# Attention and MoE layer: hidden activations kept in PSUM, router weights from Silu values, second batch's norms reordered

**Profile.** One profiled execution on the slowest core, in us unless ns is written; L12 is line 12 of the kernel. 1 busy time (PEld: TensorE's weight loads), 2 busy tenths in 40 slices (PEclk: granted clock), 3 DMA queues, 4 the chain that ended last, 5 costly groups with the idle time before them and its releaser, 6 DMA issues.

```text
span 86.4 us, 1262 instructions
## 1 busy us (share of the span) xinstructions
PE 73.5 (85%) x366; PEld 54.1 (63%) x366; DVE 65.2 (75%) x156; ACT 52.8 (61%) x114; POOL 40.6 (47%) x42
## 2 busy tenths in 40 slices
PE   4997999964989694099969996999999997999970
PEld 2254469953479492077646664688787884888960
DVE  2595898689573400297999999998999999993580
ACT  4264988732590507999707774799964998682000
POOL 5258555423416600003999959000792394709200
PEclk9999999999999999958999999999999999999999
DMA  0868599998000000000000068910000000000004
GB/s 23 248 160 241 127 342 351 333 331 263 4 0 0 0 0 4 0 0 0 0 0 0 15 152 301 342 55 0 0 0 0 0 0 0 0 4 8 0 0 121
DMA packets 9234, 7.40 MB, mean 86 GB/s; under 512 B 696, under 2 KB 7308, under 8 KB 9228
## 3 DMA queue, kind: packets, MB, share of 16 engines
q1 hardware_dynamic: 8700, 7.06, 27.0%
q10 hardware_dynamic: 528, 0.26, 1.0%
HBM read 7.04 MB, written 0.28 MB: 85 GB/s over the span
## 4 chain that ended last, share of the span: by engine, by line
PE 42%; DVE 26%; POOL 10%; ACT 7%; issue 7%; DMA 3%; SPq 0%; DVEq 0%; ACTq 0%; POOLq 0%
PE bank L914 10%; DVE hidl L715 9%; PE bank L910 9%; PE bank L911 8%; PE bank L972 4%; PE bank L819 4%; DMA xs<-in_x_dram 3%; PE bank L781 3%; POOL pT L328 3%; POOL rstd L295 3%; ACT probs L446 2%; PE bank L842 2%; POOL w1l L274 2%; POOL rstd L261 2%; ACT hidh L453 1%
## 5 line engine op out<-in xcount | busy, mean ns | idle before, releaser
L715 DVE TENSOR_TENSOR hidl<-probs,hidh 128x512 fp32r<-128x512 f32 x28 | 29.1, 1077 | 0.8 <-ACT hidh L453 0.7
L446 ACT ACTIVATE probs<-bank,const_cols 128x512 f32<-128x512 f32 x32 | 21.9, 698 | 8.3 <-DVE hidl L715 7.9
L274 POOL TENSOR_TENSOR w1l<-w1s,w1h 128x512 fp32r<-128x512 f32 x8 | 11.7, 1467 | 14.8 <-DVE hidl L715 10.8
L453 ACT CAST hidh<-probs 128x512 fp32r<-128x512 f32 x26 | 16.2, 625 | 0.9 <-PE bank L914 0.9
L914 PE MATMUL bank<-n2l,w1h 128*128 128x512 f32 (+1 forms) x38 | 14.0, 370 | 1.2 <-DVE n2l L618 1.2
L910 PE MATMUL bank<-n2h,w1h 128*128 128x512 f32 (+1 forms) x38 | 14.2, 375 | 0.5 <-POOL w1l L274 0.5
L328 POOL TENSOR_TENSOR pT<-pT 128x512 f32<-128x512 f32 x5 | 7.9, 1573 | 13.9 <-DVE pT L726 13.7
L910 PE MATMUL bank<-hidh,w2h 128*128 128x512 f32 x28 | 11.5, 412 | 3.2 <-DVE hidh L709 3.2
L911 PE MATMUL bank<-n2h,w1l 128*128 128x512 f32 (+1 forms) x38 | 13.8, 364 | 0.0
L914 PE MATMUL bank<-hidl,w2h 128*128 128x512 f32 x28 | 12.1, 431 | 1.5 <-DVE hidl L715 1.4
L911 PE MATMUL bank<-hidh,w2l 128*128 128x512 f32 x28 | 11.3, 404 | 0.0
(11 more groups left out here) (116 smaller groups left out, 107.4 us busy)
## 6 DMA issues: line engine op xcount, KB each, us to landing
w1s<-in_L_ffn_w_dram SPq DMA_DIRECT2D x8, 256.0 KB, 6.1
w2s<-in_L_ffn_w_dram SPq DMA_DIRECT2D x8, 256.0 KB, 6.1
weight_all<-weight_rows SPq DMA_DIRECT2D x7, 256.0 KB, 5.0
kv<-in_ctx_dram ACTq DMA_DIRECT2D x1, 256.0 KB, 2.9
xs<-in_x_dram SPq DMA_DIRECT2D x2, 128.0 KB, 3.0
kv<-in_ctx_dram SPq DMA_DIRECT2D x1, 256.0 KB, 3.5
out_dram<-result SPq DMA_DIRECT2D x2, 128.0 KB, 1.9
mixw<-in_L_ffn_mix_w_dram SPq DMA_DIRECT2D x1, 64.0 KB, 1.8
```

Source lines behind the costliest of these rows:

```text
L274: nc.gpsimd.tensor_tensor(w1l[:, e], w1s[:, e], w1h[:, e].bitcast(F32), ALU.subtract).then_inc(w1l_ready, 1)
L446: nc.scalar.activation(hid[:, n % H_BUFS], chunk_ps(n)[:], ACT.Silu, bias=const_cols[:, n:n + 1]).then_inc(hid_ready, 1)
L453: nc.scalar.copy(hidh[:, n % H_BUFS], hid[:, n % H_BUFS]).then_inc(hidh_ready, 1)
L715: nc.vector.tensor_tensor(hidl[:, n % H_BUFS], hid[:, n % H_BUFS], hidh[:, n % H_BUFS].bitcast(F32), ALU.subtract).then_inc(hidl_ready, 1)
```

**Starting point.**

- median of 3 runs: 88.62 us (88.44 to 89.17)
- the profiled execution: 88.48 us, span 86.4 us
- TensorE (PE) busy: 73.5 us, 85%
- VectorE (DVE) busy: 65.2 us, 75%
- ScalarE (ACT) busy: 52.8 us, 61%
- GpSimd (POOL) busy: 40.6 us, 47%
- chain that ended last: PE 42%, DVE 26%, POOL 10%, ACT 7%, issue 7%, DMA 3%

**Task.**

```python
# attention: q = layernorm(x), k = v = ctx, scores scaled per key
qk = jnp.einsum('bsd,btd->bst', q, k)
scaled_qk = qk * scale[:, None, :]
x = x + jnp.einsum('bst,btv->bsv', softmax(scaled_qk), v)
x1 = x; x = layernorm(x)                       # input of the FFN layer
n = layer_norm(x, g1, be1)
x = x + n + (n @ mix_w + mix_b)
res = x
flat = layer_norm(x, g2, be2).reshape(-1, D)
probs = jax.nn.softmax(flat @ router_w, axis=-1)
topw, topi = jax.lax.top_k(probs, TOP_K)       # TOP_K = 2
combine = jnp.sum(one_hot(topi, E) * topw[..., None], axis=1)
h = jax.nn.silu(jnp.einsum('td,edf->tef', flat, w1) + b1)
y = jnp.einsum('tef,efd->ted', h, w2) + b2
out = x1 + res + jnp.einsum('te,ted->td', combine, y)
```

**Modification.**

- Silu writes its result back to the PSUM bank that it read, for chunks 0 to 27, and both halves are split from there; only the last four chunks go to SBUF. Hidden chunks turn over in five banks, and `hidh` and `hidl` have eight buffers. A bank comes free when the low half has been read.
- The router forms `below` = logit - top - 1 and takes Silu of it and of its negative; the first divided by the second is -exp(below), and the sum over experts divides the sign and the scale away. Its steps on VectorE stand in pieces between the low halves of chunks 2, 3 and 4. The Silu table is loaded ahead of the second norm by a dummy activation.
- The second batch's first norm comes before the first batch's second norm, on VectorE and GpSimd. Five chunks instead of six are computed by halves, and the logits come between them.
- The weights of the last experts, the shifts of the residual and the weighing of the results stand at other chunks.

```diff
@@ -32,24 +32,24 @@
     LAST = NCH - FC
-    H_BANKS = 4
-    H_BUFS = 4
+    H_BANKS = 5
+    H_BUFS = 8
     Y_BANKS = 3
...
     LAST_B2_AT = 15
-    WEIGH_LAG = 11
-    FIRST_ALONE = 4
-    ROUTE_AT = 3
-    ROUTE_TURNED_AT = 5
-    EARLY = 6
+    WEIGH_LAG = 13
+    ROUTE_AT = 2
+    ROUTE_TURNED_AT = 6
+    HIGH_AT = 5
+    EARLY = 5
+    MORE = 7
     WARM_START = 7
     WARM_KEYS = 3
-    WARM_NORMS = 4
+    WARM_NORMS = 8
     WARM_INPUTS = 3
-    WARM_SECOND = 8
     ROWS = NCH + 4 + E
@@ -75,14 +75,14 @@
         x1T_ps, mix_ps = [bank[7], bank[6], bank[5], bank[2]], [bank[0], bank[3]]
-        n2T_ps, n2h_ps, logit_ps = [bank[6], bank[4]], [bank[1], bank[4]], bank[2]
-        more_hid_ps = {4: bank[0], 5: bank[3], 6: bank[4]}
-        hid_ps, y_ps = [bank[5], bank[7], bank[1], bank[6]], [bank[2], bank[0], bank[3]]
-        weightT_ps = bank[4]
-        last_y_ps, accT_ps = [bank[0], bank[3], bank[4], bank[5]], bank[2]
-        warm_ps, warm_second_ps = bank[7][:], bank[7][:, S:2 * S]
+        n2T_ps, n2h_ps, logit_ps = [bank[6], bank[4]], [bank[1], bank[3]], bank[2]
+        first_hid_ps = [bank[5], bank[7], bank[1], bank[6], bank[0], bank[3], bank[4]]
+        hid_ps, y_ps = [bank[5], bank[7], bank[1], bank[6], bank[4]], [bank[2], bank[0], bank[3]]
+        weightT_ps = bank[3]
+        last_y_ps, accT_ps = [bank[0], bank[3], bank[5], bank[7]], bank[2]
+        warm_ps = bank[7]
@@ -142,8 +142,12 @@
-        gate = sb("gate", [P, T, 2 * E])
-        gate_rest = sb("gate_rest", [P, T, 2 * E])
+        below = sb("below", [P, T, 2 * E])
+        below_rest = sb("below_rest", [P, T, 2 * E])
+        silu_below = sb("silu_below", [P, T, E])
+        silu_above = sb("silu_above", [P, T, E])
+        above_rec = sb("above_rec", [P, T, E])
+        gate = sb("gate", [P, T, E])
         gate_sum = sb("gate_sum", [P, T])
@@ -201,7 +205,11 @@
-            return more_hid_ps.get(n, hid_ps[n % H_BANKS])
+            return first_hid_ps[n] if n < MORE else hid_ps[(n - MORE) % H_BANKS]
+        def activated(n):
+            return chunk_ps(n)[:] if n < LAST else hid[:, n % FC]
@@ -291,8 +299,10 @@
             def rstd1_of(b):
-                pool.wait_ge(var1_ready, 2 * (b + 1))
-                nc.gpsimd.tensor_tensor(rstd1[:, norm1[b]], var_eps[:, norm1[b]], minus_half[:], ALU.pow).then_inc(rstd1_ready, 1)
+                c = norm1[b]
+                for half in (slice(c.start + TB, c.stop), slice(c.start, c.start + TB)):
+                    pool.wait_ge(var1_ready, 2 * (b + 1))
+                    nc.gpsimd.tensor_tensor(rstd1[:, half], var_eps[:, half], minus_half[:, 0:TB], ALU.pow).then_inc(rstd1_ready, 1)
@@ -301,15 +311,15 @@
             rstd1_of(0)
+            rstd1_of(1)
             rstd2_of(0)
-            rstd1_of(1)
             rstd2_of(1)
...
-            pool.wait_ge(hidl_ready, FIRST_ALONE)
+            pool.wait_ge(weight_ready, 1)
             first_low(3)
@@ -408,13 +418,13 @@
+            nc.scalar.activation(warm[:], warm[:], ACT.Silu)
             act.wait_ge(shift2_ready, 1)
...
                 act.wait_ge(u2_tp, b + 1)
-                if b > 0:
-                    act.wait_ge(n2h_ready, b + 1)
                 nc.scalar.activation(n2T[:, tok(b)], n2T_ps[b][:, 0:S], ACT.Identity, bias=const_cols[:, BE2],
@@ -427,35 +437,37 @@
             shifted(1)
-            second_high(3)
             turned_n2(1)
-            shifted(2)
-            shifted(3)
-            act.wait_ge(pads_ready, 1)
-            for i in range(T):
-                act.wait_ge(negtop_ready, 1)
-                nc.scalar.activation(gate[:, i, 0:E], logit_ps[:, i * E:(i + 1) * E], ACT.Exp, bias=negtop[:, i:i + 1],
-                                     accum_out=gate_sum[:, i:i + 1]).then_inc(gate_ready, 1)
+            def router_silu():
+                act.wait_ge(below_ready, 1)
+                nc.scalar.activation(silu_below[:], below[:, :, 0:E], ACT.Silu).then_inc(silu_ready, 1)
+                nc.scalar.activation(silu_above[:], below[:, :, 0:E], ACT.Silu, scale=-1.0).then_inc(silu_ready, 1)
...
                 act.wait_ge(hid_mm, n + 1)
-                if n >= H_BUFS:
-                    act.wait_ge(hidl_ready, n - H_BUFS + 1)
-                nc.scalar.activation(hid[:, n % H_BUFS], chunk_ps(n)[:], ACT.Silu,
+                nc.scalar.activation(activated(n), chunk_ps(n)[:], ACT.Silu,
                                      bias=const_cols[:, n:n + 1]).then_inc(hid_ready, 1)
...
                     act.wait_ge(hid_used, n - H_BUFS + 1)
-                nc.scalar.copy(hidh[:, n % H_BUFS], hid[:, n % H_BUFS]).then_inc(hidh_ready, 1)
+                nc.scalar.copy(hidh[:, n % H_BUFS], activated(n)).then_inc(hidh_ready, 1)
...
                 silu(n)
+                if n == DVE_HIGH:
+                    router_silu()
                 if DVE_HIGH < n <= LAST:
                     high_part(n - 1)
+                if n == 4:
+                    second_high(3)
+                if n == 5:
+                    shifted(2)
+                if n == 6:
+                    shifted(3)
@@ -480,8 +492,8 @@
             nc.vector.memset(warm[:], 0.0).then_inc(warm_set, 1)
-            nc.vector.memset(gate[:], -1.0).then_inc(pads_ready, 1)
-            step(nc.vector.memset(wanted[:], -1.0))
+            step(nc.vector.memset(below[:], 1.0))
+            step(nc.vector.memset(wanted[:], 1.0))
             step(nc.vector.memset(meanvar[:], 1.0))
@@ -576,12 +588,12 @@
                 c = norm1[b]
-                dve.wait_ge(rstd1_ready, b + 1)
+                dve.wait_ge(rstd1_ready, 2 * b + 1)
                 shift(shift1, rstd1[:, c.start + TB:c.stop], b, shift1_ready)
...
-                dve.wait_ge(rstd1_ready, i // TB + 1)
+                dve.wait_ge(rstd1_ready, 2 * (i // TB) + 1)
                 if i == 0:
@@ -593,6 +605,7 @@
                 dve.wait_ge(zb_ready, i + 1)
+                dve.wait_ge(rstd1_ready, 2 * (b + 1))
                 c = norm1[b].start + k
@@ -620,9 +633,13 @@
             def route_top():
+                logits = logit_ps[:, 0:T * E].rearrange("p (t e) -> p t e", e=E)
                 dve.wait_ge(logit_ready, 1)
-                nc.vector.reduce_max(negtop[:], logit_ps[:, 0:T * E].rearrange("p (t e) -> p t e", e=E), AX_X,
-                                     negate=True).then_inc(negtop_ready, 1)
+                step(nc.vector.reduce_max(negtop[:], logits, AX_X, negate=True))
+                settle()
+                nc.vector.scalar_tensor_tensor(out=below[:, :, 0:E], in0=logits, scalar=-1.0,
+                                               in1=negtop[:].unsqueeze(2).broadcast_to([P, T, E]),
+                                               op0=ALU.add, op1=ALU.add).then_inc(below_ready, 1)
@@ -647,31 +664,31 @@
             make_zb(1)
-            shift1_of(0)
             make_x2(0)
             make_x2(1)
+            attended(3)
+            x1_stats(3)
+            aggregate(1)
+            variances1(1)
+            shift1_of(0)
             x2_stats(0)
...
             variances2(0)
-            attended(3)
-            x1_stats(3)
-            aggregate(1)
-            variances1(1)
+            make_zb(2)
+            make_zb(3)
+            make_x2(2)
+            make_x2(3)
             dve.wait_ge(rstd2_ready, 1)
...
             make_u2(0)
-            make_zb(2)
-            make_zb(3)
-            n2_high(0)
-            make_x2(2)
-            make_x2(3)
-            n2_low(0)
+            shift1_of(1)
             x2_stats(2)
             x2_stats(3)
-            shift1_of(1)
             aggregate(1, second)
             variances2(1)
+            n2_high(0)
+            n2_low(0)
             make_u2(2)
@@ -679,21 +696,27 @@
             def route_largest():
-                dve.wait_ge(gate_ready, T)
+                dve.wait_ge(below_ready, 1)
                 for i in range(T):
-                    step(nc.vector.max(top8[:, i], gate[:, i, 0:E]))
+                    step(nc.vector.max(top8[:, i], below[:, i, 0:E]))
+                settle()
+                step(nc.vector.tensor_copy(wanted[:, :, 0:TOP_K], top8[:, :, 0:TOP_K]))
+            def route_pick():
+                dve.wait_ge(silu_ready, 2)
+                step(nc.vector.reciprocal(above_rec[:], silu_above[:]))
+                settle()
+                step(nc.vector.tensor_tensor(gate[:], silu_below[:], above_rec[:], ALU.mult))
+                for i in range(T):
+                    step(nc.vector.match_replace(below_rest[:, i], wanted[:, i], below[:, i], 0.0))
+            def route_weights():
+                settle()
+                step(nc.vector.tensor_reduce(gate_sum[:], gate[:], AX_X, ALU.add))
+                step(nc.vector.scalar_tensor_tensor(out=picked[:], in0=below_rest[:, :, 0:E], scalar=0.0, in1=gate[:],
+                                                    op0=ALU.is_equal, op1=ALU.mult))
                 settle()
```

(62 more changed lines are left out.)

**Forecast.** VectorE set the pace before; afterwards TensorE and ScalarE would share the limit. First projection at 31 + 28 x 1.40 + 1.3 ends at 71.5; tail 6.8 gives span 78.3, plus 2.1: about 80.3 us, range 77.0 to 84.0.

**Effect.** New time over old: 0.908, so faster.

The changed kernel takes 81.34 us (median of 4 executions, 80.34 to 82.02) against 88.59 us before. The ratio is 0.908, 95% interval 0.902 to 0.914. The four executions fall in two groups: 80.34 and 80.67 us with TensorE's granted clock at its full level throughout, and 82.00 and 82.02 us with a mean of 0.98. The profiled one is of the second group (82.02 us, span 79.9 us).

What follows compares the result with a forecast made beforehand.

Steps and rivals of the forecast that it cites:

- The subtraction's cost: VectorE, expert stage: low-half subtraction falls from 1077 ns to about 0.74 us, near 9 us less over 28 chunks.
- Banks and buffers: Hidden chunks: five PSUM banks turn round in 7 us against some 3.5 us of activation, copy and subtraction, so should not bind.
- TensorE and ScalarE share the limit: Expert stage, per chunk: TensorE needs 1.4 us, ScalarE 1.33, VectorE about 1.1, so the first two set the pace.
- The start: Ahead of the expert projections: first Silu near 29 us, first projection near 31 us instead of 36.71.
- The sum: First projection to end of projections: 31 + 28 x 1.40 us, plus 1.3 us, ends at 71.5 us.
- The 1.3 us: Projection stretch: allowance for ScalarE's catching up and short waits for GpSimd's weight halves.
- Tail: From the end of the projections to the span's end: 6.8 us, unchanged from the kernel before.
- offset: Time on top of the span, as in the profiled run: 2.1 us.
- The strongest rival: ScalarE's PSUM writes or bank collisions: activation and copy 0.85 us each, 1.7 a chunk, total 87.5 to 90 us; slower 0.03.

**Why the prediction was right on the size, and where its steps missed.**

The prediction was 80.3 us, range 77.0 to 84.0; measured were 81.34 us, and 80.5 in the executions at full clock. Direction and size held. That it came so near at full clock is luck: the first projection was 1.2 us later than forecast, and the way from there to the last expert's products about 1.2 us shorter (39.3 and 39.5 us in the full-clock traces with the old norm order and with the old router, against 40.5 forecast). In that stretch the count of passes was 2.3 us too high and the losses 1.1 us too low. The terms of the sum add up to 80.4.

**The main cause** has two parts of like size. First, the activations and projections start earlier: the first projection at 32.23 us instead of 36.71. Put back into the changed kernel, the old router cost 2.1 us and the old norm order 1.2 to 1.5 us. Second, VectorE no longer sets the pace, since its subtraction reads one input from PSUM: 685 ns against 1077. With the activation put back into SBUF the changed kernel took 83.85 us at full clock instead of 80.5, so 3.3 us more, and 83.91 instead of 82.02 at the lower clock. The three together are 6.6 to 6.9 of 8.1 us (88.59 to 80.5). What the rest is was not run: chunks computed by halves, where weights are split, and the low clock that followed TensorE's 3.25 idle us in the kernel before, where seven passes took 3.1 us where 1.6 would do at full clock (an estimate from 0.232 us a pass).

The parts do not simply add up, and their worth depends on the order. PSUM with eight buffers, put alone into the kernel before, won about 1 us; taken out of the changed kernel it cost up to 3.3.

**The subtraction's cost: right.** Predicted was 0.74 us each and 9 us in all; it was 0.685 and 10.1. The collision with GpSimd was read rightly from the mean of another two-input operation, and the kernel before shows it singly: 0.69 us where GpSimd was idle, 1.79 beside it. The Trainium skill, page "SBUF — State Buffer", section "Who interferes with whom", says that a VectorE instruction with two SBUF inputs contends with a GpSimd instruction that reads SBUF, and one with at most one SBUF input, outside the modes that use both ports, does not. By that rule all 28 subtractions are short wherever GpSimd works, and the trace agrees: the mean is 685 ns, the undisturbed time, and one that ran beside GpSimd (at 39.91 us) took 0.68.

**Banks and buffers: right for the steady work, wrong at one place.** The prediction held that five banks, kept until the low half is read, turn round in 7 us against some 3.5 us of activation, copy and subtraction, and should not bind. From 45 us on they did not. But TensorE's wait of 1.9 us before 40.64 us was for a bank: chunk 11's product goes where chunk 6's had been. Chunk 6's last pass started at 32.00 us and its low half ended at 40.6, more than 8 us later. Its high half was done at 37.7, but VectorE was at two copies of weights until 39.9. The 3.5 us counted the three steps and not the other work in the engines' queues. Had the bank come free with the activation, as in the kernel before, it would have been free at 35.9 us.

The prediction also did not price the eight buffers. PSUM alone on the kernel before, with four banks and four buffers, took 92.9 us against 89.05, and with eight buffers 88.3. With four, ScalarE waited 12.0 us for buffers. Holding the bank until the low half is read ties the hidden product to the split, and four buffers tie the split to the projection; together they make TensorE wait for itself.

**"TensorE and ScalarE share the limit": half right.** In steady work a pass took 0.23 us, six of them 1.39 us a chunk, as forecast. ScalarE did activation and copy in 0.66 + 0.59 = 1.25 us and waited some 0.2 us for TensorE in each chunk. TensorE alone is the limit.

**The start: missed by 1.2 us.** The first Silu (the activation) came at 28.75 us (forecast near 29), but the first projection at 32.23, not 31. Its high half was ready at 30.9. TensorE was busy without a gap until then, with the rest of the halves, the logits and the chunks 5 and 6 that its order puts first. The forecast took the projection to follow the activation, where the engine's own queue came last. The run with the old router shows it from the other side: an activation 3.95 us later moved the projection by only 2.0 us.

**The sum: a count too high, a loss too low.** For the way behind the first projection the forecast took 28 x 1.40 us. That counts six passes for each projection, but the hidden products run ahead: behind the first projection stand 28 x 3 + 25 x 3 = 159 passes, 36.9 us at 0.232, not 39.2. The 1.3 us were meant for catching up and for short waits for GpSimd's weight halves. For those TensorE never waited. Lost were the 1.9 us before chunk 11 and, in half of the executions, 1.5 us more at a low clock (82.0 against 80.5). The wait's cause was not foreseen. VectorE's two weight copies have their input and output in SBUF and took 1.15 and 1.48 us beside GpSimd, 0.42 without it. With GpSimd's work held back by 2 us they took 0.42 again, the bank came free in time, the wait went, and the time fell to 78.97 us, by 1.6 us at full clock. The prediction named the collision for the subtraction and did not look where else it would fall.

Tail (6.8 us forecast, 79.9 - 73.1 = 6.8 measured) and offset (2.1 us) held.

**The strongest rival did not come.** It was that ScalarE's writes to PSUM, or a collision with VectorE on the bank, lengthen activation and copy to 0.85 us each. The activation into PSUM took 676 ns, no more than the 698 ns into SBUF, and the copy 611 ns against 625. The Trainium skill, page "ScalarE: Activation LUTs", section "Step-by-step: what each stage is for", says that PSUM is the nearer port for ScalarE's output; the trace agrees, by 0.66 us for chunks written to PSUM and 0.69 for the last ones written to SBUF.

**What to carry to other kernels.**

Where an operation of VectorE with two SBUF inputs is on the path and GpSimd works beside it, compare its mean with a like one that reads PSUM: the difference is VectorE time that keeping one input in PSUM gives back. Then count what the longer hold on the bank ties together, with all that stands in the queues between product and low half: on the kernel before the same edit lost 4% with four buffers for the halves and won 1% with eight, and in the changed kernel one late low half kept a bank and cost 1.9 us. When the subtractions are out of GpSimd's way, look at the SBUF to SBUF copies that are left: moving GpSimd's work 2 us was worth 1.6 us.

**What the runs showed of the hardware.**

- A copy on VectorE is slower from PSUM. The high halves of the first two chunks took 0.43 and 0.42 us from SBUF (before) and 0.68 us each from PSUM (after), while the two-input subtraction takes 0.69 from either when GpSimd is idle. The Trainium skill, page "VectorE: DVE Perf Modes", section "Why PSUM operands drop a tier", says that a PSUM operand shuts out the mode that uses both SBUF read ports for one tensor; the trace agrees.
- The granted clock fell after TensorE's idle stretches, but not each time. After a wait of 1.9 us near 39 us the changed kernel's profiled execution was at 0.5 from 41.2 to 44.6 us. With the old norm order TensorE waited the same 1.9 us, and with the old router 1.74 and 1.8 us, and both profiled executions kept 1.00. When VectorE set the pace the fall cost nothing (83.85 us at full clock, 83.91 with a fall); in the changed kernel, where TensorE sets it, it cost 1.5 us (80.5 and 82.0), and with the old router 0.5 (82.6 and 83.07).
